# Layer two's operand turns: squares by the vector engine and plain transfers in place of transposes on the tensor engine

**Trace summary.** One profiled execution on the slowest core, in us unless ns is written; L12 is line 12 of the kernel. 1 busy time (PEld: TensorE's weight loads), 2 busy tenths in 40 slices (PEclk: granted clock), 3 DMA queues, 4 the chain that ended last, 5 costly groups with the idle time before them and its releaser, 6 DMA issues.

```text
span 2105.2 us, 38541 instructions; the slowest of 8 cores (2098.0 to 2105.2 us)
## 1 busy us (share of the span) xinstructions
PE 1995.2 (95%) x13186; PEld 1217.5 (58%) x13186; DVE 1272.1 (60%) x1982; ACT 788.0 (37%) x1654; POOL 477.3 (23%) x915
## 2 busy tenths in 40 slices
PE   3797999999999999999996999999999999999998
PEld 2674776667767677766772454444444544455444
DVE  4425555437777677877755555565556555665564
ACT  3212556553322232323312443344334433443342
POOL 2002111103444444444431111110111011101110
PEclk9998999999999999999998999999999999999999
DMA  9942556642433324333248011011111111111100
GB/s 203 169 80 77 147 147 192 179 126 96 126 120 115 95 80 127 115 114 110 90 140 254 26 51 51 26 51 51 51 35 41 51 51 41 36 51 51 47 25 31
DMA packets 76994, 193.09 MB, mean 92 GB/s; under 512 B 10112, under 2 KB 23424, under 8 KB 75392
## 3 DMA queue, kind: packets, MB, share of 16 engines
q1 hardware_dynamic: 42176, 97.54, 14.3%
q0 software_dynamic: 16192, 59.52, 11.7%
q10 hardware_dynamic: 18432, 33.56, 5.6%
HBM read 157.82 MB, written 50.33 MB: 99 GB/s over the span
## 4 chain that ended last, share of the span: by engine, by line
PE 74%; DMA 11%; DVE 5%; issue 4%; POOL 3%; ACT 2%; ACTq 0%; DVEq 0%; SPq 0%; POOLq 0%
PE psO L987 21%; PE psG L810 20%; PE psG L957 15%; PE psBU L957 5%; PE psO L822 4%; PE psO L831 4%; DMA w<-w13T 2%; DMA TQ<-f1T 2%; DMA TQ<-f2T 2%; DMA f2h<-TO 1%; DMA f1h<-TO 1%; PE psO L779 1%; PE psBU L761 1%; DMA xoh<-X 1%; PE psO L864 1%
## 5 line engine op out<-in xcount | busy, mean ns | idle before, releaser
L810 PE MATMUL psG<-ZT,w 128*128 128x256 bf16 x5376 | 619.9, 276 | 27.0 <-DVE GV L1084 14.9
L810 PEld LDWEIGHTS psG<-ZT,w 128*128 128x128 bf16 x5376 | 526.5, 99 | 112.9 <-issue 40.5
L987 PE MATMUL psO<-f2q,HQT 128*128 128x512 fp8e4 x2048 | 447.2, 379 | 2.8 <-DVE HQT L1310 2.8
L957 PE MATMUL psG<-f1q,XQT 128*128 128x512 fp8e4 x1536 | 360.8, 382 | 6.3 <-DVE XQT L1224 5.3
L730 ACT ACTIVATE H<-PRE 128x512 f16<-128x512 f32 x256 | 160.4, 626 | 499.2 <-DVE PRE L1296 498.9
L987 PEld LDWEIGHTS psO<-f2q,HQT 128*128 128x128 bf16 x2048 | 200.3, 98 | 244.2 <-issue 3.1
L613 ACT ACTIVATE GS<-psG 128x256 bf16<-128x256 f32 x352 | 133.2, 380 | 410.6 <-PE psG L810 406.3
L822 PE MATMUL psO<-w2sb,GV 128*128 128x512 bf16 x1256 | 286.5, 381 | 0.0
L1084 DVE TENSOR_TENSOR GV<-GS,psG 128x256 bf16<-128x256 bf16 x336 | 140.1, 417 | 179.2 <-ACT GS L613 173.0
L957 PEld LDWEIGHTS psG<-f1q,XQT 128*128 128x128 bf16 x1536 | 145.8, 98 | 161.9 <-issue 12.3
L1296 DVE SCALAR_TENSOR_TENSOR PRE<-psG,SC,B1T 128x512 f32<-128x512 f32 x192 | 143.7, 749 | 151.2 <-PE psG L957 151.2
(11 more groups left out here) (111 smaller groups left out, 1869.1 us busy)
## 6 DMA issues: line engine op xcount, KB each, us to landing
X<-x SPq DMA_DIRECT2D x32, 512.0 KB, 4.8
xoh<-X SPq DMA_DIRECT2D x32, 512.0 KB, 4.6
TQ<-f1T ACTq DMA_DIRECT2D x64, 256.0 KB, 3.6
TQ<-f2T ACTq DMA_DIRECT2D x64, 256.0 KB, 3.4
TQ<-f1T POOLq DMA_DIRECT2D x64, 256.0 KB, 3.8
TQ<-f2T POOLq DMA_DIRECT2D x64, 256.0 KB, 3.6
XO<-xoh SPq DMA_DIRECT2D x32, 512.0 KB, 3.3
out<-XO SPq DMA_DIRECT2D x32, 512.0 KB, 2.9
```

The lines of the kernel that those rows point to most:

```text
L810: mm = e.matmul(psG[n % 3][0:fsz, k * TT:(k + 1) * TT], w13[:, at:at + fsz], ZT[:, c, :], start=(c == 0), stop=(c == NC - 1))
L957: mm = e.matmul(PS6[n % 4][:], XQT[i % 2][:, c, :], f1q[:, c, g * 512:(g + 1) * 512], start=(c == 0), stop=(c == NC - 1))
L987: mm = e.matmul(PS7[h], HQT[:, fc, :], f2q[:, fc, h * 512:(h + 1) * 512], start=(fc == 0), stop=(fc == F2 // 128 - 1))
```

**Old kernel.**

| | before |
|---|---|
| time, median of 3 runs | 2109.39 us (2106.61 to 2113.58) |
| profiled execution's own time | 2106.72 us |
| its span, slowest core (core 1) | 2105.2 us |
| PE busy | 95% of the span |
| DVE busy | 60% |
| ACT busy | 37% |
| PE busy from 1200 to 2000 us | 100%, granted clock 1.00 |
| DMA share from 1200 to 2000 us | 0.13 to 0.14 |
| DVE busy from 1400 to 1600 us | 120.87 of 200 us |

**Reference program.**

```python
def act_quant(x):
    scale = 127.0 / jnp.clip(jnp.max(jnp.abs(x), axis=-1, keepdims=True), 1e-05)
    q = jnp.clip(jnp.round(x * scale), -128.0, 127.0) / scale
...
def bitlinear(x, w, b):
    xq = act_quant(rmsnorm(x))
    wq = weight_quant(w)
    return jnp.einsum('bsd,fd->bsf', xq, wq) + b
...
h = bitlinear(x, w1, b1)                  # 1024 -> 4096
h = jax.nn.gelu(h, approximate=False)
return bitlinear(h, w2, b2)               # 4096 -> 1024
```

**Change tried.** Each pair of neighbouring bf16 values is taken as one 32-bit word. VectorE's transpose turns every 32 x 32 square of such words where it stands (`XR` to `XB`, `HQ` to `HB`). Sixteen transfers, one for each pair of a source and a destination group of 32 partitions, then put the squares in their places in `XQT` or `HQT`, in runs of 128 bytes: 128 runs in each x-transfer and 512 in each h-transfer. After that one partition holds two neighbouring features, interleaved; the matmuls read their stationary operand with a step of two elements, and the weights are loaded in matching order of rows. All transfers go by the queue of SyncE. `HQT` has two buffers instead of one, and so has the PSUM of `dn`.

```diff
+    pairs = lambda ap: ap.rearrange("(c p e) t -> p c e t", p=128, e=2)
...
-    XQT = [sbA(s2, "XQT%d" % i, [128, NC, 128], BF16) for i in range(2)]
+    XB = [sbA(s2, "XB%d" % i, [128, D], BF16) for i in range(2)]
+    XQT = [sbA(s2, "XQT%d" % i, [128, D // 256, 128, 2], BF16) for i in range(2)]
...
-    HQT = sbA(s2, "HQT", [128, F2 // 128, 128], BF16)
+    HB = sbA(s2, "HB", [128, F2], BF16)
+    HQT = [sbA(s2, "HQT%d" % i, [128, F2 // 256, 128, 2], BF16) for i in range(2)]
...
+        def move(dst, src, done):
+            src = src[:].rearrange("p (c k m) -> p c k m", k=4, m=64)
+            dst = dst[:].rearrange("p c t e -> p c (t e)")
+            for a in range(4):
+                for k in range(4):
+                    e.dma_start(out=dst[32 * k:32 * (k + 1), :, 64 * a:64 * (a + 1)],
+                                in_=src[32 * a:32 * (a + 1), :, k, :]).then_inc(done, 16)
+
+        def move_x(i):
+            q.wait_ge(v_xb2, i + 1)
+            if i >= 2:
+                q.wait_ge(p_m6, 8 * (i - 1))
+            move(XQT[i % 2], XB[i % 2], d_xt[i % 2])
...
                 for i in range(3):
                     load_xr(i)
+                for i in range(2):
+                    move_x(i)
                 e.dma_start(out=B1T[:], in_=brow(b1d, F2)).then_inc(d_b, 16)
                 e.dma_start(out=B2T[:], in_=brow(b2d, D)).then_inc(d_b, 16)
                 for g in range(8):
-                    e.dma_start(out=f1q[:, :, g * 512:(g + 1) * 512],
-                                in_=rearr(f1h)[:, :, g * 512:(g + 1) * 512]).then_inc(d_f1[g], 16)
+                    for k in range(2):
+                        e.dma_start(out=f1q[:, k::2, g * 512:(g + 1) * 512],
+                                    in_=pairs(f1h)[:, :, k, g * 512:(g + 1) * 512]).then_inc(d_f1[g], 16)
...
+        def move_h(i):
+
+            q.wait_ge(v_hb, i + 1)
+            if i >= 2:
+                q.wait_ge(p_m7, 2 * (i - 1))
+            move(HQT[i % 2], HB, d_ht)
...
+        move_h(0)
         for i in range(NB):
             if i + 3 < NB:
                 load_xr(i + 3)
             if i + 2 < NB:
+                move_x(i + 2)
+            if i + 2 < NB:
                 load_xo(i + 2)
+            if i + 1 < NB:
+                move_h(i + 1)
             store_out(i)
...
-                    mm = e.matmul(PS6[n % 4][:], XQT[i % 2][:, c, :],
+                    mm = e.matmul(PS6[n % 4][:], XQT[i % 2][:, c // 2, :, c % 2],
                                   f1q[:, c, g * 512:(g + 1) * 512],
...
-                if (i, g) in TURN_H:
-                    turn_h(i - 1, TURN_H[i, g])
-                if (i, g) in TURN_X:
-                    turn_x(i + 1)
...
+        def dn(i):
+            if i < 2:
+                q.wait_ge(v_ev, 2 * (NT - 1) + i + 1)
             else:
...
-            q.wait_ge(a_ht, 2 * (i + 1))
-            q.wait_ge(v_ht, 2 * (i + 1))
+                q.wait_ge(v_fin, 2 * (i - 1))
+            q.wait_ge(d_ht, 256 * (i + 1))
...
-            e.tensor_copy(out=XQT[i % 2][:], in_=chunks(PST[0])).then_inc(v_xt, 1)
+            e.transpose(out=XB[i % 2][:].bitcast(F32), in_=XR[i % 3][:].bitcast(F32)).then_inc(v_xb2, 1)
...
+        def squares(out, in_, done):
+
+            e.transpose(out=out[:].bitcast(F32), in_=in_[:].bitcast(F32)).then_inc(done, 1)
+
+        def squares_h(i):
+            q.wait_ge(v_hq, i + 1)
+            if i:
+                q.wait_ge(d_ht, 256 * i)
+            squares(HB, HQ, v_hb)
```

More of the change, by code:

```diff
@@ L186, in build @@
                                           ("p_tu", "p_tz", "v_ut", "a_ut", "a_zt", "v_zt")]
-    p_tx, v_xt, p_th2, a_ht, v_ht = [sem(k) for k in ("p_tx", "v_xt", "p_th2", "a_ht", "v_ht")]
+    v_xb2, d_xt, v_hb, d_ht = sem("v_xb2"), [sem("d_xt%d" % i) for i in range(2)], sem("v_hb"), sem("d_ht")
     psG = [psA("psG%d" % i, [128, 512]) for i in range(3)]
@@ L192, in build @@
     inO = [psO[b][:, 0:512].bitcast(BF16) for b in range(2)]
-    PST = [psO[0][:, h * 512:(h + 1) * 512].bitcast(BF16) for h in range(2)]
-    PS7 = [psO[1][:, h * 512:(h + 1) * 512] for h in range(2)]
+    PS7 = [[psO[i][:, h * 512:(h + 1) * 512] for h in range(2)] for i in range(2)]
     PS6 = [psG[0], psG[1], psG[2], psBU]
@@ L258, in build @@
     SKIP = ((P2_FIRST, 2), (P2_FIRST, 6))
[L260 to L263, removed]
     def gvs(t, fs):
@@ L314, in load_xr @@
             if i >= 3:
-                q.wait_ge(p_tx, i - 2)
+                q.wait_ge(v_xb2, i - 2)
             e.dma_start(out=XR[i % 3][:], in_=rows(xqh, i)).then_inc(d_xr[i % 3], 16)
@@ L361, in sync_prog @@
         for g in range(4):
-            e.dma_start(out=f2q[:, 8 * g:8 * (g + 1), :],
-                        in_=rearr(f2h)[:, 8 * g:8 * (g + 1), :]).then_inc(d_f2[g], 16)
+            e.dma_start(out=f2q[:, 8 * g:8 * (g + 1), :].rearrange("p (c e) t -> p c e t", e=2),
+                        in_=pairs(f2h)[:, 4 * g:4 * (g + 1)]).then_inc(d_f2[g], 16)
         q.wait_ge(v_ev, NB)
@@ L717, in act_prog @@
         centre(NT - 1, 1)
[L719 to L722, removed]
         for i in range(NB):
@@ L738, in act_prog @@
                              accum_out=MS8[:, g:g + 1]).then_inc(a_hsq, 1)
[L739 to L742, removed]
     def pe_prog(e):
@@ L869, in down_0 @@
                     mm.then_inc(p_o, 1)
[L871 to L879, removed]
         q.wait_ge(d_id, 16)
@@ L941, in pe_prog @@
                     turn_z(t + 1, b)
[L942 to L945, removed]
+            for h in range(2):
+                down(t, 1, h)
         def up(i):
@@ L949, in up @@
                 n = 8 * i + g
-                q.wait_ge(v_xt, i + 1)
+                q.wait_ge(d_xt[i % 2], 256 * (i // 2 + 1))
                 if i == 0:
-                    q.wait_ge(d_f1[g], 16)
+                    q.wait_ge(d_f1[g], 32)
                     q.wait_ge(v_gv, NF * NT)
@@ L960, in up @@
                 mm.then_inc(p_m6, 1)
-                if (i, g) in TURN_H:
-                    turn_h(i - 1, TURN_H[i, g])
-                if (i, g) in TURN_X:
-                    turn_x(i + 1)
[L966 to L969, removed]
-            else:
[L971 to L980, removed]
-            q.wait_ge(a_ht, 2 * (i + 1))
-            q.wait_ge(v_ht, 2 * (i + 1))
+        def dn(i):
+            if i < 2:
+                q.wait_ge(v_ev, 2 * (NT - 1) + i + 1)
+            else:
+                q.wait_ge(v_fin, 2 * (i - 1))
+            q.wait_ge(d_ht, 256 * (i + 1))
             for h in range(2):
@@ L986, in dn @@
                         q.wait_ge(d_f2[fc // 8], 16)
-                    mm = e.matmul(PS7[h], HQT[:, fc, :], f2q[:, fc, h * 512:(h + 1) * 512],
+                    mm = e.matmul(PS7[i % 2][h], HQT[i % 2][:, fc // 2, :, fc % 2], f2q[:, fc, h * 512:(h + 1) * 512],
                                   start=(fc == 0), stop=(fc == F2 // 128 - 1))
@@ L994, in pe_prog @@
                 up(i + 1)
-            else:
-                for k in range(4):
-                    turn_h(i, k)
             dn(i)
@@ L1219, in dve_prog, with squares_x @@
         add_out(1, 1)
-        def copy_x(i):
-            q.wait_ge(p_tx, i + 1)
+        def squares_x(i):
+            q.wait_ge(d_xr[i % 3], 16 * (i // 3 + 1))
             if i >= 2:
-                q.wait_ge(p_m6, 8 * (i - 1))
-            e.tensor_copy(out=XQT[i % 2][:], in_=chunks(PST[0])).then_inc(v_xt, 1)
+                q.wait_ge(d_xt[i % 2], 256 * (i // 2))
+            e.transpose(out=XB[i % 2][:].bitcast(F32), in_=XR[i % 3][:].bitcast(F32)).then_inc(v_xb2, 1)
         nxt = [0]
@@ L1277, in dve_prog @@
             tern(t, 7 if last else 3)
+            if last:
+                for i in range(2):
+                    squares_x(i)
             add_out(t, 0)
@@ L1285, in dve_prog @@
             if last:
-                copy_x(0)
                 stats_out(t, 1)
@@ L1306, in hmax @@
                             op=ALU.max, apply_absolute_value=True).then_inc(v_hm, 1)
-        def copy_h(i, k):
-            q.wait_ge(p_th2, 4 * i + k + 1)
-            e.tensor_copy(out=HQT[:, 8 * k:8 * (k + 1), :], in_=chunks(PST[k % 2])).then_inc(v_ht, 1)
         def first(i):
@@ L1319, in first @@
                 if g:
-                    if (i, g - 1) in TURN_H and TURN_H[i, g - 1] % 2:
-                        copy_h(i - 1, TURN_H[i, g - 1])
                     hmax(i, g - 1)
[L1323 to L1326, removed]
+                if g == 3 and i + 2 < NB:
+                    squares_x(i + 2)
             hmax(i, 7)
@@ L1340, in quant_h @@
             if i:
-                q.wait_ge(p_th2, 4 * i)
+                q.wait_ge(v_hb, i)
             e.tensor_scalar(out=HQ[:], in0=H[i % 2][:], scalar1=-HALF, scalar2=None,
                             op0=ALU.add).then_inc(v_hq, 1)
+        def squares(out, in_, done):
[5 more added lines that the diff above has]
+            squares(HB, HQ, v_hb)
         def skip_b(i):
@@ L1355, in final @@
```

(7 more changed lines are left out.)

**Effect.** The kernel now needs 3.9% more time.

The changed kernel takes 2190.83 us (median of 4 runs, 2187.75 to 2196.86), the kernel before beside it 2108.99 us. The ratio is 1.0389, with a 95% interval of 1.036 to 1.0417: the change costs about 82 us. The profiled execution spans 2189.1 us on its slowest core (core 6), 83.9 us more than before.

The account below looks back on a forecast made before the run. The prediction took TensorE to bound layer two and summed 2109 - 67 (transposes) + 6 (last block) + 5 (delayed start) = 2053 us, about 2062 us with a little of the move showing; range 2042 to 2190 us.

Parts of the forecast that it names:

- TensorE binds layer two: Layer two: matmuls follow without a gap, so removing five transpose sets (2.25 us) cuts the block period from 29.9 to 27.6 us.
- H is ready 9.4 us after dn begins: Layer-two block: quantised H ready 9.4 us after second matmuls begin, squares about 2 us, leaving the move some 15 us.
- The move takes 10 to 15 us and is just hidden: Layer-two block: sixteen transfers of H, 1 MB in 8192 runs of 128 bytes, estimated at 10 to 15 us, just hidden.
- The strongest way to the other side: Layer two: transfers priced by runs, move about 26 us, period about 33 us, time 2215 us; slower given 0.40.
- The 40 in its (40 + 26)/2: Term in the slower case's layer-two period of about 33 us, where matmuls wait in every second half-block.
- The last block waits for the bare move: End of layer two: the last block waits for the unhidden move, 6 us more than its transposes and copies.
- The 32 x-transfers ahead of the first weight's loads (f1q): Start of layer two: 32 x-transfers queued before the f1q loads delay the stage by some 5 us.
- The forecast's own price of 0.32 to 0.65 us an issue: Issuing the move's transfers: 0.32 to 0.65 us each, 5 to 10 us in all.
- forecast 67: Layer two: removing the transpose sets would save 67 us over some 30 blocks.
- a little of the move showing: Layer two: part of the move of H left unhidden, raising the forecast from 2053 to about 2062 us.
- the forecast's bound by runs: Move of H priced by number of runs at the f1q loads' rate: 30 us, against 7.6 us by bytes.

**Why the prediction was wrong.**

The forecast was 2062 us, with 2042 to 2190 as the range; the time was 2190.83. The kernel became 82 us slower instead of some 47 us faster. In what follows, dn stands for the second matmuls of a block, the squares are VectorE's transposes of 32 x 32 squares, and the move of H is its sixteen transfers from SBUF to SBUF.

**The main cause.** A load of x from HBM (into the buffer XR) was closed into a loop with the transfers of H. SyncE issues in order. In every block the load of XR came behind the sixteen h-transfers, which wait for the squares of H; VectorE, also in order, needed that XR for the squares of x in the middle of its next block, before it could finish the next H. The changed kernel's period became that loop's, 31.9 us in the mean. In the block read it was 31.8 us: 2.4 for the squares of H, 10.8 for issuing the move, 0.7 for the store, 3.8 for the load, 11.2 for the rest of the block up to the scaling of H, 2.9 for scaling and rounding it. With nothing changed but loading XR one block earlier the period was 27.63 us and the kernel took 2076.5 us, 0.981 of the kernel before (0.978 to 0.984), and VectorE's wait for XR fell from 266.2 us to 2.4. With the loads left alone and VectorE's squares of x put behind those of H it took 2075.5 us. Each of these one-step edits gives back some 115 to 120 us of the 2190.8; the transfers of 128-byte runs, and their number, were the same in all three.

The Trainium skill, "DMA: Bandwidth & Descriptors", section "Anatomy of one DMA — SWDGE (gpsimd) path", says that "DMA engines do not wait on semaphores": the wait is made by the issuing sequencer before it sends the transfer off. That section tells of transfers issued by GpSimd; those here are SyncE's. If the sequencer takes its transfers in order, by that rule a wait in front of one holds every transfer behind it, and the trace agrees: XR's load, whose own conditions had been met long before, was issued 0.1 us after the store ahead of it, at 1633.46 us.

Point by point:

- *TensorE binds layer two, and without the 2.25 us of transposes in each block the floor is 27.6 us.* Right: both edits that open the loop run at 27.63 us without a wait, against 29.86 before.
- *H is ready 9.4 us after dn begins, and its squares take about 2 us more, which leaves some 15 us for the move.* This is the step that failed. It took the moment from the trace of before as if VectorE's schedule would stand. The squares took 2.31 us, as estimated, but in the changed kernel they were done only 19.0 us after dn had begun (1621.9 against 1602.88), because VectorE had waited 8.7 us for XR just ahead. With XR loaded earlier they were done after 11.9 us, as the forecast had it. The order of loads behind waiting transfers in the one queue, and the in-order work behind them on VectorE, stood in the code of the change; the forecast has no term for it.
- *The move takes 10 to 15 us and is just hidden.* Right in size: sixteen issues take 10.7 us and the last one lands 2.1 us after its start, so the move takes some 12.2 us (dn began 12.3 us after the first issue, 1634.29 against 1622.02). With the loop open it is hidden by nearly 3 us: the last transfer, by the same 2.1 us, has landed near 1632.3 us, and is wanted at 1635.2.
- *The strongest way to the other side: the move takes 26 us and the period is 33 us, 2215 us.* It came near in number and was wrong in mechanism: the period was 31.9 us with a move of 12.2 us. That the measured time lies between the range and this rival says nothing for it. The 40 in its (40 + 26)/2 is not worked out from anything, and the range, with 2190 as its end, left the rival's own 2215 us out.
- *The last block waits for the bare move, 6 us more.* Right: 24.52 us from the 31st dn to the last instead of 18.27. Another 2.7 us behind it was not foreseen: after its wait of 10.55 us the last dn took 16.80 us instead of 13.97.
- *The 32 x-transfers ahead of the first weight's loads (f1q) delay the start by about 5 us.* Mis-sized: from each core's first load of XR to its first dn it became 14 us longer (80.8 to 94.7, medians of the 8 cores), and the first dn of the slowest core came 17.8 us later, 8.2 of which arose before any x-transfer. The forecast's own price of 0.32 to 0.65 us an issue makes 10 to 21 us of 32 transfers; they took 20.76 us, behind a wait for the squares, and f1q followed at 1136.3 us instead of 1094.3. With the f1q loads moved forward this stretch took 84.6 us, some 10 us less, and no core was above 86.6 where none had been under 91.1; in time the difference was inside the intervals (1.0344 against 1.0389 of before). In the kernel with earlier XR loads the same order gained 8 us on the median core and none that can be seen on the slowest.

With the loop opened by loading XR earlier, the profiled span was 2067.0 us, near the forecast's 2062. That is in part luck. Against the kernel before, 30 periods gave back 64.6 us (forecast 67) and the last block cost 6.2 us (forecast 6), with 2.7 us more behind it. The 9 us that the forecast had added for a little of the move showing did not come, and a first dn that came 17.5 us later instead of 5 took their place.

**What to carry to other kernels.**

When transfers that wait for late results join an in-order queue, list what stands behind them and who needs it, and go around until you come back: a load can join two engines in a loop that no engine's busy time shows. Give such loads a place in the queue, or a lead of one more block, so that the engine which makes the late results never waits for a load that stands behind the last of them. And an engine's schedule read from the old trace is good for the new kernel only where nothing new can make that engine wait.

**What the runs showed of the hardware.**

The price of issuing did not follow the number of runs. The issues of the changed kernel by line (duration of one in ns, minimum/median/maximum, first and last start):

```profile
L313 SPq DMA_DIRECT2D XQT<-XB x512: 585/601/1772, 1114.3 to 2125.6; - x171
L313 SPq DMA_DIRECT2D HQT<-HB x512: 585/629/1799, 1177.2 to 2166.2; - x171
```

An x-transfer has 128 runs and an h-transfer 512, and both took SyncE about 0.6 us, against 0.32 us for a load of one block of XO (a load from HBM) in the kernel before. So in a steady block the sixteen issues, and not the 8192 runs, set the length of the move.

The runs of 128 bytes were far cheaper than the forecast's bound. From the DMA view of 1400 to 1800 us, first of the changed kernel, then of the kernel before (packets, MB, and the time of the packets as a share of the 16 DMA engines):

```profile
q1 hardware_dynamic: 143369, 33.37, 38.8%
```

```profile
q1 hardware_dynamic: 5908, 17.82, 13.3%
```

The difference is 25.5% of 16 engines in 400 us, 1632 us of engine time for 137461 more packets: 11.9 ns each. An engine's 512 runs of one h-move then cost 6.1 us, less than the 10.7 us of issuing. By this estimate the forecast's bound by runs (3.8 us for an engine's 64 runs of 512 bytes, 59 ns each) was far too high; it had come from loads out of HBM that shared the engines with other work. The Trainium skill, "DMA: Bandwidth & Descriptors", section "Why small descriptors are slow (HBM only)", says that transfers from SBUF to SBUF do not suffer the penalty of small ones. These rows agree only in part. The added 15.55 MB took 1632 us of engine time, 105 us a MB, where the transfers of the kernel before took 851 us for 17.82 MB, 48 us a MB: byte for byte the short runs cost twice as much.

Short waits cost TensorE some of its clock, and not every time. Stretches of the changed kernel (us, then busy us of PE, PEld, DVE, ACT, POOL, the granted clock, DMA share, GB/s):

```profile
1602.90:1606.00 3.10, 3.10 (x11) 1.29 (x12) 0.48 (x1) 0.00 (x0) 0.00 (x0) 0.70 0.76 217
...
1634.40:1648.00 13.60, 13.60 (x64) 6.17 (x63) 7.74 (x13) 5.08 (x12) 2.44 (x4) 1.00 0.40 95
```

After a wait of 3.23 us the granted clock was 0.70 of full speed (2.4 GHz) in the next 3.1 us, part of them at the lower level of 1.2 GHz, and dn took 15.66 us. After the next wait, of 1.93 us, it stayed at 1.00 and dn took 13.97. The length of the wait alone does not decide it; two other blocks of the same run have it the other way round:

```profile
1254.01 13.97 PE L976 MATMUL psO<-f2q,HQT 128*128 128x512 fp8e4 x64 [3.25 <-DMA HQT<-HB]
...
1317.25 15.66 PE L976 MATMUL psO<-f2q,HQT 128*128 128x512 fp8e4 x64 [2.04 <-DMA HQT<-HB]
```

What does decide it no run here shows. In the steady blocks it cost the kernel nothing, as TensorE is not in the chain of waits there.
